# Row sums taken by the context matmul instead of by query-major exponentials

## What was changed

- The values are stored as 64 columns per head, 32 of them ones (`v_ones`), so that a context matmul of 512 queries gives 32 rows of context and 32 copies of the row sums. A group has 4 matmuls of 512 columns in two column tiles of 64, where it had 16 of 256 columns in four tiles of 32.
- `row_sums` is gone. The masked scores are written to a small BF16 tile that nobody reads.
- The maxima of a step are reduced in one instruction, split, and turned by VectorE's transpose of 32 x 32 blocks; four DMAs carry them into `qs`.
- The unscaled context and its row of sums are stored. The sums of three blocks are loaded, inverted and spread together near the end, those of the last block by themselves. A whole block is scaled after it is loaded (GpSimd, and VectorE for the last).
- The last `attention_out` and what follows it come later among the feed-forward steps, and one set of expert weights is loaded later.

```diff
+        v_ones = [at(f"v_ones{i}", [P, NT // 2, H, 2 * HD], F32, where) for i, where in enumerate((M_MASKED, M_V))]
+        dropped = at("dropped", [P, 2, TB], BF16, M_TURN)
...
 def add_context(n, h, g):
                     for j in (2 * g, 2 * g + 1):
                         for i in range(2):
-                            for t in range(2):
-                                at = (2 * i + t) * HD
-                                mm = pe.matmul(ps[at:at + HD, 6 + h % 2, 0:TB // 2],
-                                               v_all[:, 2 * j + i, h * HD:(h + 1) * HD],
-                                               weights[:, j % 4, i, t * (TB // 2):(t + 1) * (TB // 2)],
-                                               start=(j == 0), stop=(j == 7), tile_position=(0, at))
+                            at = 2 * i * HD
+                            mm = pe.matmul(ps[at:at + 2 * HD, 6 + n % 2, :],
+                                           v_ones[j // 4][:, (2 * j + i) % (NT // 2), h, :],
+                                           weights[:, j % 4, i, :], start=(j == 0), stop=(j == 7),
+                                           tile_position=(0, at))
...
-                def row_sums(n, b, h, a):
-
-                    act.wait_ge(negmax_ready, TPB * n + a + 1)
-                    act.activation(masked[:, a % 2, :], masked[:, a % 2, :], ACT.Exp,
-                                   bias=negmax[:, h % 2, a:a + 1],
-                                   accum_out=rowsum[:, h % 4, a:a + 1]).then_inc(rowsum_ready, 1)
...
 def maxima(n, par, beside):
-                        if k == 0:
-
-                            at_least(dve, rowsum_ready, TPB * n + a - 1)
                         wait_apart(dve, maxima_scores, UNITS * n + u + 1)
-                        dve.tensor_tensor_reduce(masked[:, a % 2, k * 512:(k + 1) * 512], ps[:, u % 2, :],
+                        dve.tensor_tensor_reduce(dropped[:, u % 2, :], ps[:, u % 2, :],
...
+                def shift_step(m, k):
+                    if k == 0:
+                        dve.tensor_reduce(negmax, piecemax[:, m % 2, :, :], AX.X, ALU.max, negate=True)
+                    elif k == 1:
+                        dve.tensor_copy(shifts[:, 0:TPB], negmax)
+                    elif k == 2:
+                        dve.tensor_tensor(shifts[:, TPB:2 * TPB], negmax, shifts[:, 0:TPB].bitcast(F32), ALU.subtract)
+                    elif k == 3:
+                        dve.transpose(turned_shifts[:, m % 2, :], shifts[:, :].bitcast(F32))
...
+                def add_halves(n):
+                    dve.wait_ge(context_added, 4 * n + 6)
+                    dve.wait_ge(context_summed, n + 1)
+                    dve.tensor_copy(part[:, :], ps[2 * HD:4 * HD, 6 + n % 2, :])
+                    at_least(dve, context_out[(n - 1) % 2], 16 + 32 * ((n - 1) // 2 + 1) if n else 0)
+                    dve.wait_ge(part_ready, n + 1)
+                    dve.tensor_tensor(total[:, :], ps[0:2 * HD, 6 + n % 2, :], part[:, :], ALU.add)
...
+                def store_context(n, b, h):
+                    sp.wait_ge(context_summed, n + 2)
+                    sp.dma_start(ctx_out[h, :, bass.ds(b * TB, TB)], total[0:HD, :])
+                    sp.dma_start(sum_cols[n:n + 1, :], total[HD:HD + 1, :])
+                def load_sums(i):
+                    contexts_stored((LB - 1, LB)[i])
+                    sp.dma_start(sums_t[i][:, :, :], sum_cols[block_rows(i), :].rearrange("h (p a) -> p h a", a=TPB))
+                def store_inv(i):
+                    sp.wait_ge(inv_ready, i + 1)
+                    sp.dma_start(inv_rows[block_rows(i), :].rearrange("h (p a) -> p h a", a=TPB), inv_t[i][:, :, :])
+                def load_inv(b):
+                    for i in range(H):
+                        c, at_ = i // HPC, i % HPC * HD
+                        sp.dma_start(rT[b // LB][at_:at_ + HD, c, :],
+                                     inv_rows[b * H + i:b * H + i + 1, :].rearrange("o t -> (o t)")
+                                     .partition_broadcast(HD))
...
 def scale_context(b):
+                    pool.tensor_tensor(cT[:, b % 2, :, :], cT[:, b % 2, :, :], rT[0][:, :, :], ALU.mult)
...
 # VectorE, after the hidden steps of block 0
+                dve.tensor_tensor(cT[:, 1, :, :], cT[:, 1, :, :], rT[1][:, :, :], ALU.mult).then_inc(context_scaled, 1)
...
 # TensorE
                     hidden(0, f)
                     if f == 3:
                         turn_h2(1)
-                    elif f == 5:
-                        attention_out(3)
                 for f in range(FC):
                     hidden(1, f)
+                    if f == 1:
+                        attention_out(3)
```

More of the change, by code:

```diff
@@ L210, in graph_attention_and_experts @@
         negmax_ready = sem("negmax_ready")
-        rowsum_ready = sem("rowsum_ready")
-        sums_out = [sem(f"sums_out{i}") for i in range(2)]
-        negmax_turned = sem("negmax_turned")
         shift_high = sem("shift_high")
         shift_split = sem("shift_split")
+        shift_turned = sem("shift_turned")
         shift_rows = [sem(f"shift_rows{i}") for i in range(4)]
@@ L247, in graph_attention_and_experts @@
         extra = at("extra", [P, WH], F32, M_MASKB + 5 * KB)
[L248 to L258, removed]
+        part = at("part", [2 * HD, TB], F32, M_PART)
+        total = at("total", [2 * HD, TB], F32, M_PART + 2 * KB)
+        SMALL = M_PART + 4 * KB
+        piecemax = at("piecemax", [P, 2, TPB, UPT], F32, SMALL)
+        shifts = at("shifts", [P, HD], F32R, SMALL + 128)
+        turned_shifts = at("turned_shifts", [P, 2, HD], F32, SMALL + 256)
+        credit = at("credit", [P, 6], F32, SMALL + 512)
+        dropped = at("dropped", [P, 2, TB], BF16, M_TURN)
+        negmax = shifts[:, 2 * TPB:3 * TPB].bitcast(F32)
+        LB = NB - 1
+        rT = [at(f"rT{i}", [P, DC, TB], F32, where) for i, where in enumerate((M_MASKB + 9 * KB, M_WALL))]
+        sums_t = [at(f"sums_t{i}", [P, w * H, TPB], F32, where)
+                  for i, (w, where) in enumerate(((LB, M_MASKB + 13 * KB), (1, SMALL)))]
+        inv_t = [at(f"inv_t{i}", [P, w * H, TPB], F32, where)
+                 for i, (w, where) in enumerate(((LB, M_MASKB + 14 * KB), (1, SMALL + 128)))]
         adjT_t = adjT.rearrange("(i p) t -> p i t", p=P)
@@ L480, in store_shift @@
                 def store_shift(n, h):
-                    sp.wait_ge(shift_split, n + 1)
-                    for r, rows in enumerate((shift_hi, shift_lo)):
-                        sp.dma_start(qs[KR + r:KR + r + 1, h % 4, :].bitcast(F32), rows[:, h % 2, :].bitcast(F32))\
+                    sp.wait_ge(shift_turned, n + 1)
+                    to = qs[KR:KR + 2, h % 4, :].bitcast(F32).rearrange("k (a q r) -> k a q r", a=TPB, r=HD)
+                    for q in range(P // HD):
+                        sp.dma_start(to[:, :, q, :], turned_shifts[q * HD:q * HD + 2 * TPB, h % 2, :])\
@@ new lines, in store_context, with contexts_stored, block_rows @@
+                    sp.dma_start(ctx_out[h, :, bass.ds(b * TB, TB)], total[0:HD, :]).then_inc(context_out[h % 2], 16)
+                    sp.dma_start(sum_cols[n:n + 1, :], total[HD:HD + 1, :]).then_inc(context_out[h % 2], 16)
+                def contexts_stored(b):
+                    for i in range(2):
+                        sp.wait_ge(context_out[i], 16 + 32 * (H // 2) * (b + 1))
+                def block_rows(i):
+                    return slice(0, LB * H) if i == 0 else slice(LB * H, NB * H)
@@ L516, in load_context @@
                 def load_context(b):
-                    for i in range(2):
-                        sp.wait_ge(context_out[i], 16 + 32 * (H // 2) * (b + 1))
+                    contexts_stored(b)
                     sp.dma_start(cT[:, b % 2, :, :], ctx_cols[:, b * TB:(b + 1) * TB]
@@ L639, in _ @@
                         store_shift(n + 1, (n + 1) % H)
-                        store_sums(n + 1, (n + 1) % H)
-                    load_inv(n, b, h)
+                    if n == N - H + 2:
+                        store_inv(0)
+                        load_inv(0)
+                    elif n in (N - H + 3, N - H + 4):
+                        sp.wait_ge(context_scaled, n - (N - H + 2))
+                        load_inv(n - (N - H + 2))
+                    if n:
+                        store_context(n - 1, *divmod(n - 1, H))
+                    if n == N - H + 1:
+                        load_sums(0)
                     if n == 0:
@@ L663, in _ @@
                         load_set(sp, ffn_w, 0, ffn_in)
-                for n in (N - 2, N - 1):
-                    store_context(n, *divmod(n, H))
+                store_context(N - 1, *divmod(N - 1, H))
+                load_sums(1)
                 sp.wait_ge(attn_ready, 4)
                 load_context(3)
+                store_inv(1)
                 sp.wait_ge(scores_ready, 8 * N)
-                sp.wait_ge(context_summed, N + 1)
+                load_inv(3)
                 load_x(0)
@@ L676, in _ @@
```

(118 more changed lines are left out.)

79 lines of the change are left out of this document (28 added, 51 removed).

## The program it belongs to

```python
q = (ht @ Wq + bq).reshape(T, H, HD) / jnp.sqrt(jnp.float32(HD))
k = (hs @ Wk + bk).reshape(S, H, HD)
v = (hs @ Wv + bv).reshape(S, H, HD)
logits = jnp.einsum('thd,shd->hts', q, k)
logits = jnp.where(edge_mask[None] != 0, logits, NEG)
probs = jax.nn.softmax(logits, axis=-1)
ctx = jnp.einsum('hts,shd->thd', probs, v).reshape(T, D)
attn = ctx @ Wo + bo
```

## Baseline

| | before |
|---|---|
| time, median of 3 | 1026.6 us (1026.29 to 1027.51) |
| span of the profiled execution | 1022.0 us |
| PE busy | 940.2 us (92%) |
| DVE busy | 675.5 us (66%) |
| ACT busy | 726.5 us (71%) |
| POOL busy | 550.1 us (54%) |

### Profiler output for the unedited kernel

How to read it: one execution, slowest core, us unless ns; L and a number is a source line. 1 busy time by engine, 2 the same in 40 slices (tenths; PEclk the granted TensorE clock), 3 DMA queues, 4 the chain that set the end, 5 groups by cost and what they waited for, 6 DMA issues and landing times. The chain is left out here.

```text
span 1022.0 us, 20745 instructions
## 1 busy us (share of the span) xinstructions
PE 940.2 (92%) x6686; PEld 571.0 (56%) x6750; DVE 675.5 (66%) x2002; ACT 726.5 (71%) x913; POOL 550.1 (54%) x485
## 2 busy tenths in 40 slices
PE   2797999999999999999999999989958999999993
PEld 1364444444444444444444455457646898898872
DVE  7787777887878887879787865646653644343331
ACT  4554999899999899998999985735513645545551
POOL 6647387767575767666666887201464423223311
PEclk9898999999999999999999999989986999999997
DMA  9597766754547544376466445771544322322323
GB/s 294 165 265 207 206 212 217 268 173 134 169 150 276 172 172 164 128 262 206 141 228 214 160 169 212 273 326 42 189 144 165 66 44 49 60 44 45 49 34 98
DMA packets 74298, 168.43 MB, mean 165 GB/s; under 512 B 13586, under 2 KB 42386, under 8 KB 68242
## 3 DMA queue, kind: packets, MB, share of 16 engines
q1 hardware_dynamic: 50354, 97.99, 29.5%
q0 software_dynamic: 19984, 67.93, 22.0%
q10 hardware_dynamic: 3856, 1.19, 0.5%
HBM read 120.84 MB, written 61.96 MB: 179 GB/s over the span
## 5 line engine op out<-in xcount | busy, mean ns | idle before, releaser
L1071 DVE CUSTOM_DVE_ANT_0 masked<-ps,maskA 128x512 f32<-128x512 f32 x512 | 346.2, 688 | 96.4 <-PE ps L1788 94.1
L1587 ACT ACTIVATE masked<-masked,negmax 128x2048 f32<-128x2048 f32 x128 | 256.6, 2005 | 33.5 <-DVE negmax L1077 30.6
L1788 PE MATMUL ps<-ks,qs 96*128 96x512 f32 x512 | 256.0, 534 | 13.1 <-DVE piecemax L1071 12.9
L1690 ACT ACTIVATE weights<-ps 128x1024 f32<-128x1024 f32 x256 | 248.5, 1009 | 19.7 <-PE ps L1813 19.2
L1811 PE MATMUL ps<-qs,ks 98*128 98x512 f32 x512 | 225.8, 500 | 0.6 <-DMA qs<-shift_lo 0.5
L1813 PE MATMUL ps<-maskB,identb 128*128 128x512 bf16 x448 | 176.0, 393 | 0.0
L1788 PEld LDWEIGHTS ps<-ks,qs 96*128 96x128 f32 x512 | 98.9, 193 | 96.2 <-DVE piecemax L1071 81.3
L957 POOL DMA_INDIRECT sum_rows<-y,ids x39 | 60.2, 1543 | 153.7 <-DVE y L1302 129.4
L1825 PE MATMUL ps<-weights,v_all 128*32 128x256 f32 x2048 | 137.1, 385 | 0.0
L797 POOL TENSOR_SCALAR maskB<-adjB 128x1024 bf16<-128x1024 int32 x32 | 116.5, 3642 | 37.4 <-DMA adjB<-in_adjT 34.0
L1813 PEld LDWEIGHTS ps<-maskB,identb 128*128 128x128 bf16 x512 | 50.0, 98 | 127.8 <-issue 125.3
(11 more groups left out here) (231 smaller groups left out, 1158.6 us busy)
## 6 DMA issues: line engine op xcount, KB each, us to landing
expert_rows<-pad_rows POOLq DMA_DIRECT2D x73, 272.0 KB, 5.9
split_weights<-whl POOLq DMA_DIRECT2D x36, 512.0 KB, 3.4
adjA<-in_adj SPq DMA_DIRECT2D x16, 1024.0 KB, 7.5
adjB<-in_adjT SPq DMA_DIRECT2D x32, 512.0 KB, 5.6
wall<-split_weights SPq DMA_DIRECT2D x16, 1024.0 KB, 16.3
wch<-in_w1T POOLq DMA_DIRECT2D x14, 512.0 KB, 5.6
wch<-in_w2T POOLq DMA_DIRECT2D x14, 512.0 KB, 5.9
xr<-expert_rows SPq DMA_DIRECT2D x16, 272.0 KB, 2.8
```

The costliest lines, as they stand in the source:

```text
L1071: dve.tensor_tensor_reduce(masked[:, a % 2, k * 512:(k + 1) * 512], ps[:, u % 2, :], maskA[:, a, k * 512:(k + 1) * 512], 1.0, NO_EDGE, ALU ...
L1587: act.activation(masked[:, a % 2, :], masked[:, a % 2, :], ACT.Exp, bias=negmax[:, h % 2, a:a + 1], accum_out=rowsum[:, h % 4, a:a + 1]).t ...
L1690: act.activation(weights[:, j % 4, :, :], ps[:, 2 + 2 * (j % 2):4 + 2 * (j % 2), :], ACT.Exp).then_inc(weights_ready, 1)
L1788: pe.matmul(ps[:, u % 2, :], qs[0:KR, h % 4, a * P:(a + 1) * P], ks[0:KR, h, k * 512:(k + 1) * 512], start=True, stop=True)\
```

## Timing with the edit

Change in run time: +10.5%.

| | before | after |
|---|---|---|
| time, median | 1026.4 us (4 runs, 1022.3 to 1027.5) | 1131.8 us (4 runs, 1127.1 to 1138.4) |
| ratio | | 1.105 (95% interval 1.100 to 1.109) |
| span of the profiled execution | 1022.0 us | 1125.3 us |
| PE busy | 940.2 us | 1035.7 us |
| DVE busy | 675.5 us | 667.3 us |

The change costs about 105 us, where 51 us were to be won. ScalarE lost 243 us of work as meant, and TensorE's busy time grew by 95 us.

A forecast was written before the change was run, and what follows sets the result against it. ScalarE was taken to bound the kernel before, then TensorE: 10.8 + 3.4 = 14.2 us a head, plus 0.9 of stalls 15.1. Heads save 50 us, the front 5, the tail costs 4: net 51 less, 975 us, range 950 to 1003.

The forecast's parts named there:

- ScalarE sets the pace, and removing 8 of a head's 16.7 us on it lets the head shrink: Attention stage: query-major exponentials take 8 of a head's 16.7 us on ScalarE; without them TensorE or VectorE takes over.
- the 50 us that were to be won in the heads: Attention heads: each falls from 16.7 to 15.1 us, 1.6 us less, over 31 heads 50 us.
- The new context group is 4 matmuls of 512 columns, two side by side, 2 x 0.43 = 0.86 us: TensorE's context work: a group falls from about 1.0 us to 0.86 us, so 3.4 us a head.
- The way to the other side: Context matmuls: 64-column tiles not side by side, 1.7 us a group, head 18.4 us, near 1080 us; slower had chance 0.08.
- 48 matmuls at 0.225 us, 10.8 us a head: TensorE's key scores: two 512-column matmuls start 0.45 us apart, so the 48 of a head need 10.8 us.
- The 0.6 us a head for the doubled copy and sum: VectorE's context copy and sum, 1.4 us in one stretch between maxima, stall TensorE some 0.6 us with two score banks.
- The other 0.3 us a head, for the mask conversions: Attention heads: the mask conversions add 0.3 us on average to a head.
- 4 us for the late scaling: Tail: the last block's sums go out, in, are inverted, out and in before the last attention projection, 4 us on the path.
- 5 us from the front: Front: dropping the seven row sums before the first head may give 5 us.

The follow-up runs named there:

- bf16_context: The changed kernel with values, ones and weights in BF16 instead of float32, tiles and all the rest kept: 1022.4 us in one run.

## Afterwards

### Why the prediction was wrong

The prediction was 975 us, from 1026 us, in a range of 950 to 1003 us; the kernel took 1131.8 us. The main cause of the loss is the context matmul on TensorE: a group takes 1.87 us instead of 1.00 us, because its tiles are 64 columns wide and only two stream side by side. (A tile here is the 64 or 32 stationary columns of a context matmul, placed by `tile_position`; a group is the context matmuls of two j, four groups to a head.) With four tiles of 32 put back into the changed kernel, and with them the row sums left out, the time fell from 1131.8 to 1053.8 us, 78 us of the about 105. With the sums left out in the same way but two tiles kept, one run took 1121.7 us, so that 68 of the 78 us go with the tiles alone.

- **"ScalarE sets the pace, and removing 8 of a head's 16.7 us on it lets the head shrink": wrong.** The 94% of ScalarE (140.84 of 150 us) was read as the limit, although PE stood at 98.8% (148.20 us) in the same row. With the exponentials alone, and VectorE's wait for them, taken out of the kernel before, ScalarE fell to 73.8 of 150 us and the time stayed: 1023.5 us, ratio 0.9997 (0.9981 to 1.0014). A head was 16.7 us with and without them. This removes all the 50 us that were to be won in the heads.
- **"The new context group is 4 matmuls of 512 columns, two side by side, 2 x 0.43 = 0.86 us": wrong by a factor of two.** The four were counted in the source, while their price and the 16 of the old group were read from the trace. A float32 matmul of the context leaves two records there, so the old group was 8 matmuls, and the price of 0.216 us for 256 columns was that of one record, half a matmul. The new group is 8 records of 512 columns at 0.43 us, two side by side: 1.7 us, and 1.87 us were measured. The same count in matmuls, from the source alone, has the factor: before, 8 matmuls x 256 columns / 4 tiles = 512 columns one after the other, in 1.00 us; after, 4 x 512 / 2 = 1024, in 1.87 us. The values of the earlier trace rows are counted alike: 32 matmuls in the source, 64 records in the trace, so the 16 records in 3.46 us are 8 matmuls of 256 columns at 0.43 us each. A record of 512 columns took 0.43 us as well: the 8 of the query projections from 51.04 to 54.47 us in the kernel before. In BF16 the four matmuls of the group left 4 records instead of 8 and took 0.55 us.
- **The way to the other side (the two tiles do not run side by side, 1.7 us a group, a head of 18.4 us, 1080 us): the size per group was nearly right, the reason wrong.** A head took 19.6 us, since the group took 1.87 us and the next step was also too low. The tiles do run side by side: 8 records of 0.43 us are 3.4 us of streaming, done in 1.87 us. Nor is it the ones: with 32 stationary columns in the same two tiles the group took 1.84 us and the kernel 1121.7 us in its one run. The four tiles of the kernel before ran side by side too: 16 records of 0.216 us, 3.46 us of streaming, took 1.00 us.
- **"48 matmuls at 0.225 us, 10.8 us a head" for the scores: too low.** All but the context group took 3.01 us of each of a head's four cycles, 12 us a head. The price is that of one score and one mask matmul, 0.45 us together, where matmuls follow each other closely. Behind a context group the gap was wider: the first piece started at 306.23 us and the next matmul at 306.56 us, 0.33 us later. What the rest of the 1.2 us a head is was not located.
- **The 0.6 us a head for the doubled copy and sum: about right, where TensorE has no slack.** With four tiles and the group at 1.0 us, narrowing both to 256 columns again took the head from 17.2 to 16.7 us and the kernel from 1053.8 to 1041.5 us. In the changed kernel itself TensorE waits only 2.1 us of 400 for VectorE, so there this stretch hides almost whole. The other 0.3 us a head, for the mask conversions, was not tested.
- **4 us for the late scaling: too low.** With the context in four tiles and its copy and sum narrow again, the stretch from the first attention projection to the first down projection was still 77.7 us against 65.8 us, with TensorE waiting 7.6 us for GpSimd's scaling of block 2 and 5.2 us for VectorE's of block 3. In the changed kernel, too, TensorE waits 5.9 us for GpSimd's scaling, before which GpSimd issues transfers of weights and padding rows:

```profile
721.38 0.75 POOL L801 DMA_DIRECT2D split_weights<-whl  x1 [0.30 <-POOL whl L799]
722.09 1.53 POOL L805 DMA_DIRECT2D expert_rows<-pad_rows  x3
723.59 2.40 POOL L824 TENSOR_TENSOR cT<-cT,rT 128x1024 f32<-128x1024 f32 x1
726.04 6.11 PE L1852 MATMUL ps<-wo,cT 128*128 128x256 f32 x16 [5.87 <-POOL cT L824]
```

- **5 us from the front: not had.** The first key-major scores start at 101.83 us before and 101.19 us after.

Taken off one after the other, the parts are: two tiles instead of four, with the sums left out, 78 us; the wide copy and sum 12 us; and 17.5 us that are left over the kernel before (1024.0 us beside that run, ratio 1.018, 1.014 to 1.022), of which 12 us are the stretch of the late scaling and about 5 us were not located. No run took the first two in another order; in the changed kernel itself the wide copy and sum hide almost whole (2.1 us of waiting in 400).

### What to carry to other kernels

Extra stationary columns (64 instead of 32) cost next to nothing here, 1.87 against 1.84 us a group, but with them the kernel had two tiles side by side instead of four, and that cost 0.87 us a group. Count the columns streamed one after the other, matmuls x columns / tiles side by side (512 took 1.00 us here and 1024 took 1.87 us), with the matmuls and their price both from the source or both from the trace. An engine that is busy for 94% of a stage, as ScalarE was here, need not set its pace while another is busy for 99%, as TensorE was: with the exponentials alone removed from the kernel before, the time moved by less than 0.2%. Where two engines pass two buffers back and forth, look for what a saving on one brings back as waits for the other: with values, ones and weights of the changed kernel in BF16, 1.3 us less in each of 128 groups brought 109 us (1131.8 to 1022.4 us in one run) and not 169, and TensorE's waits for VectorE before its pieces rose from 2.1 to 32.5 us in 400.

### What the runs showed of the hardware

- A float32 matmul of the context left two records in the trace (1024 for the 512 of the changed kernel, 2048 for the 1024 of the kernel before) and a BF16 one a single record (512 for the 512 of bf16_context); a group of four matmuls of 512 columns took 1.87 us in float32 and 0.55 us in BF16. The score pieces, whose operands are declared float32r and stand as f32 in the trace, left one record each (512 for 512). One key-score matmul and one BF16 mask matmul, both of 512 columns, took 0.45 us together.
- A group of 8 float32 matmuls of 256 columns in four tiles took 1.00 us, one of 4 of 512 columns in two tiles 1.87 us.
- At the same two tile positions, a stationary operand of 64 columns cost 1.87 us a group and one of 32 columns 1.84 us.
- VectorE's copy and sum from PSUM grew with the columns: from 427 ns at 64x256 to 693 ns at 64x512 for the copy, from 417 to 683 ns for the sum. The maxima took 688 ns with float32 output and 687 ns with BF16.
